# Probabilities times values with the values as stationary operand, in four column groups

**Profile.** The page is one execution under the profiler, slowest core; times in us unless marked ns, Lnnn a source line. Parts: engine busy times, 40 slices in busy tenths (PEclk is TensorE's granted clock), DMA queues, the critical chain, the costliest instruction groups (busy, mean ns, idle before and its releaser), DMA issues.

```text
span 855.4 us, 15537 instructions
## 1 busy us (share of the span) xinstructions
PE 752.2 (88%) x4270; PEld 607.6 (71%) x4271; DVE 512.1 (60%) x1611; ACT 254.7 (30%) x777; POOL 275.9 (32%) x275
## 2 busy tenths in 40 slices
PE   0779999996779999999997549999999998999996
PEld 0657777874658887888875427777777776888885
DVE  5165777675466566666662584444444447777775
ACT  3424444453114445444452002222222232000000
POOL 5114343331312231323311492960800005232230
PEclk9799999998889999999996679999999999999998
DMA  9540011110500001101200722753533223232232
GB/s 317 173 141 26 27 50 38 43 57 29 189 26 15 15 26 37 38 14 69 92 25 25 242 68 87 246 179 102 172 105 103 98 74 87 74 97 87 75 97 73
DMA packets 41026, 75.70 MB, mean 89 GB/s; under 512 B 7632, under 2 KB 13776, under 8 KB 40976
## 3 DMA queue, kind: packets, MB, share of 16 engines
q1 hardware_dynamic: 28224, 40.27, 14.7%
q0 software_dynamic: 7568, 25.43, 9.1%
q10 hardware_dynamic: 5184, 9.44, 3.0%
HBM read 48.65 MB, written 26.48 MB: 88 GB/s over the span
## 4 chain that ended last, share of the span: by engine, by line
PE 73%; DVE 8%; issue 7%; ACT 6%; SPq 2%; DMA 2%; POOL 1%; ACTq 0%; DVEq 0%; POOLq 0%
PE s_ps L911 12%; PE s_ps L947 9%; PE m_ps L781 7%; PE o_ps L845 6%; PE s_ps L806 6%; PE p_ps L837 6%; PE o_ps L964 5%; ACT probs L1024 5%; PE s_ps L775 4%; PE m_ps L931 3%; PE m_ps L775 3%; PE o_ps L931 3%; PE m_ps L690 3%; PE p_ps L690 2%; PE s_ps L721 1%
## 5 line engine op out<-in xcount | busy, mean ns | idle before, releaser
L1024 ACT ACTIVATE probs<-probs,neg_max 128x128 f32<-128x128 f32 (+1 forms) x256 | 113.6, 446 | 57.9 <-DVE neg_max L1238 57.8
L911 PE MATMUL s_ps<-big_r,q_r 128*128 x432 | 105.1, 399 | 0.8 <-DVE q_r L1414 0.6
L806 PE MATMUL s_ps<-big_r,q_r 128*128 128x512 f32 x288 | 95.1, 442 | 6.6 <-DVE bias_v L1193 5.5
L845 PEld LDWEIGHTS o_ps<-bias_v,p_sb 128*128 128x128 f32 x768 | 96.4, 196 | 3.4 <-DVE o_h L1262 2.3
L845 PE MATMUL o_ps<-bias_v,p_sb 128*128 128x32 f32 x768 | 97.8, 272 | 0.0
L911 PEld LDWEIGHTS s_ps<-big_r,q_r 128*128 128x128 f32 x432 | 81.0, 190 | 23.5 <-issue 7.1
L1238 DVE CUSTOM_DVE_ANT_0 probs<-s_ps,bias_v 128x128 f32<-128x128 f32 (+1 forms) x256 | 77.9, 354 | 31.0 <-PE s_ps L806 21.4
L621 POOL DMA_INDIRECT expert_in<-h_sb,slot_u x32 | 32.9, 1028 | 180.9 <-DVE slot_u L1298 176.0
L947 PE MATMUL s_ps<-big_r,q_r 128*128 128x512 f32 x336 | 80.2, 394 | 2.6 <-DVE big_r L1343 1.9
L837 PE MATMUL p_ps<-ident,probs 128*128 128x128 f32 x384 | 62.4, 287 | 16.2 <-ACT probs L1024 14.5
L947 PEld LDWEIGHTS s_ps<-big_r,q_r 128*128 128x128 f32 x336 | 62.0, 188 | 16.1 <-DVE big_r L1343 2.7
(11 more groups left out here) (228 smaller groups left out, 1328.2 us busy)
## 6 DMA issues: line engine op xcount, KB each, us to landing
expert_out<-probs ACTq DMA_DIRECT2D x36, 256.0 KB, 2.0
big<-in_L_ffn_routed_w_dram SPq DMA_DIRECT2D x12, 512.0 KB, 7.4
big<-in_L_ffn_routed_w_dram POOLq DMA_DIRECT2D x12, 512.0 KB, 5.7
x_sb<-expert_in SPq DMA_DIRECT2D x19, 256.0 KB, 2.6
xn<-expert_in SPq DMA_DIRECT2D x19, 256.0 KB, 2.9
x_sb<-in_x_dram SPq DMA_DIRECT2D x17, 256.0 KB, 2.6
big<-in_mask_BxSxS_bk_dram SPq DMA_DIRECT2D x4, 1024.0 KB, 10.3
out_dram<-acc SPq DMA_DIRECT2D x16, 256.0 KB, 2.0
```

The source lines that it names most:

```text
L806: ins = nc.tensor.matmul(bank[n % width.banks].rearrange("p (h k) -> p h k", h=width.hpg), q_part[i][:, h0 // 4 * P:(h0 // 4 + 1) * P], k_ ...
L845: ins = nc.tensor.matmul(o_ps[:, h * DH:(h + 1) * DH], p_sb[n % 2][:, k * P:(k + 1) * P], vals[width][:, tile_k * D + h * DH:tile_k * D + ...
L911: ins = nc.tensor.matmul(bank[k], row_part[k][i][:, c * P:(c + 1) * P], big_r[:, ds(at[k] + (ring_at[j] + c * 2 * F), 2 * F)], start=c == ...
L1024: nc.scalar.activation(p, p, ACT.Exp, bias=neg_max[:, s:s + 1], scale=-1.0, accum_out=row_sum[:, s:s + 1]).then_inc(exp_ok, 1)
```

**Timings so far.**

| what | value |
|---|---|
| time, median of 3 runs | 857.64 us (857.4 to 862.64) |
| span of the profiled execution, first to last instruction | 855.4 us |
| PE busy | 752.2 us (88%) |
| DVE busy | 512.1 us (60%) |
| ACT busy | 254.7 us (30%) |
| chain that ended last | PE 73%, DVE 8%, issue 7%, ACT 6% |
| of it, PE o_ps L845 (`pv`) | 6% |
| 280 to 340 us (width TWO), PE busy | 59.25 of 60 us |
| 100 to 150 us (width ONE), PE busy | 47.52 of 50 us |

**Computes.**

```python
Q = einsum(x_norm, Wq) + bq; K = einsum(ctx, Wk) + bk; V = einsum(ctx, Wv) + bv   # float32
scores = einsum('bhqd,bhkd->bhqk', Q, K) * 32 ** -0.5
scores = where(mask, -inf, scores)
A = softmax(scores, axis=-1)
out = einsum('bhqk,bhkd->bhqd', A, V).transpose(0, 2, 1, 3).reshape(2, 1024, 512)
x = x + einsum('btd,od->bto', out, Wo) + bo
```

**Patch.**

`pv` takes the values of one head (128 keys x 32 columns) as the stationary operand and the turned probabilities (128 keys x 128 queries) as the moving one, so the result stands turned, with four heads side by side on the partitions. `o_turn` is gone. The softmax factors must now be turned too: VectorE writes them out as 128x512 (`norm_wide`), TensorE turns that by four float32 matmuls against the identity (`spread`), ScalarE copies it to `norm_sb`, and VectorE multiplies with it in `o_norm`. For width TWO the four products of a chunk are issued in the order 0, 2, 1, 3. The hunks with declarations alone are left out.

```diff
--- before.py
+++ after.py
@@ -86,6 +86,7 @@
         self.scored = SCORED // self.groups
         self.turned = TURNED // self.chunks
         self.kv = max(1, 2 // ktiles)
+        self.issue = (0, 2, 1, 3) if ktiles == 2 else (0, 1, 2, 3)
     def pairs(self, chunk):
@@ -105,28 +106,28 @@
 STEPS = {
-    ONE: """new scores 2, next x_turn, new p_turn 1, new pv 0, new keep, old o_turn,
+    ONE: """new scores 2, next x_turn, new p_turn 1, new pv 0, new keep,
             new scores 3, old o_proj, new exp 2, new p_turn 2, new pv 1, new exp 3, old h_norm,
             next q_proj, next q_rest, next mask_rest, new p_turn 3, old h_turn, new pv 2, next scores 0, next exp 0,
-            old router, next scores 1, new sums, new pv 3, next exp 1, new o_norm, next p_turn 0, old rank""",
-    TWO: """new scores 3, new p_turn 1, new exp 2, new scores 4, new pv 0, old o_turn,
+            old router, next scores 1, new sums, new pv 3, new spread, next exp 1, new o_norm, next p_turn 0, old rank""",
+    TWO: """new scores 3, new p_turn 1, new exp 2, new scores 4, new pv 0,
             new p_turn 2, new pv 1, new keep, old o_proj, new exp 3,
             new scores 5, new p_turn 3, next x_turn, new pv 2, new exp 4,
             new scores 6, new p_turn 4, next q_proj, new pv 3, new exp 5, old h_norm,
             new scores 7, new p_turn 5, next q_rest, next mask_rest, new pv 4, new exp 6,
             next scores 0, new p_turn 6, old h_turn, new pv 5, new exp 7,
             next scores 1, new p_turn 7, old router, new pv 6, next exp 0,
-            next scores 2, next p_turn 0, new sums, new pv 7, next exp 1, new o_norm, old rank""",
+            next scores 2, next p_turn 0, new sums, new pv 7, new spread, next exp 1, new o_norm, old rank""",
     WIDE: "new x_turn, new q_proj, "
           + ", ".join(f"new scores {g}, new exp {g}, " + ", ".join(f"new p_turn {WIDE.cpg * g + c}, new pv {WIDE.cpg * g + c}" for c in range(WIDE.cpg))
                       for g in range(WIDE.groups))
-          + ", new sums, new o_norm, new o_turn, new o_proj, new h_norm, new h_turn, new router, new rank",
+          + ", new sums, new spread, new o_norm, new o_proj, new h_norm, new h_turn, new router, new rank",
 }
-ENTRY = """next x_turn, next kv_turn 0, old o_turn, next kv_turn 1, next q_proj, next q_rest, old o_proj, next mask_rest,
+ENTRY = """next x_turn, next kv_turn 0, next kv_turn 1, next q_proj, next q_rest, old o_proj, next mask_rest,
            old h_norm, next kv 0, old h_turn, old router, next kv 1, old rank,
            next scores 0, next exp 0, next scores 1, next exp 1, next p_turn 0, next scores 2"""
-OLD_ALONE = "old o_turn, old o_proj, old h_norm, old h_turn, old router, old rank, old rows_end"
+OLD_ALONE = "old o_proj, old h_norm, old h_turn, old router, old rank, old rows_end"
 def steps(order, tiles):
@@ -220,6 +221,7 @@
         row_sum = sb("row_sum", [P, H + 8])
         seen = sb("seen", [P, H])
         norm = sb("norm", [P, H])
+        norm_wide = o_t
         logits = sb("logits", [P, E])
         top = sb("top", [P, 8])
         top_at = sb("top_at", [P, 8], U32)
@@ -335,6 +337,7 @@
         bank = [s_ps[:, i * 512:(i + 1) * 512] for i in range(4)]
         q_bank = {ONE: bank[2], TWO: m_ps[:], WIDE: m_ps[:]}
         r_bank = {ONE: bank[3], TWO: m_ps[:], WIDE: m_ps[:]}
+        n_bank = {ONE: bank[2], TWO: bank[3], WIDE: m_ps[:]}
         mask_in, weights_in, small_in, shared_in = [sem(f"mask_in{i}") for i in range(2 * B)], [sem(f"weights_in{i}") for i in range(4)], sem("small_in"), sem("shared_in")
@@ -755,19 +758,20 @@
                             pe.wait_ge(slot_ok, BASE + t)
                         elif first:
                             pe.wait_ge(max_ok, BASE + H * t)
+                            pe.wait_ge(spread_ok, BASE + t)
                         elif width is TWO and "old" in tiles:
                             pe.wait_ge(ln2_step, 3 * tiles["old"] + 1)
                         else:
                             pe.wait_ge(q_ok, 4 * t)
+                            pe.wait_ge(spread_ok, BASE + t - 1)
                         turn(q_to, xn).then_inc(x_turned, 1)
-                    if step == "o_turn":
-                        pe.wait_ge(o_ok, BASE + t + 1)
-                        if width is TWO or "new" not in tiles:
-
-                            pe.wait_ge(slot_ok, BASE + t)
-                            if "new" in tiles:
-                                pe.wait_ge(q_ok, 4 * (tiles["new"] + 1))
-                        turn(m_ps, o_h).then_inc(o_turned, 1)
+                    if step == "spread":
+
+                        pe.wait_ge(norm_step, 4 * (t + 1))
+                        for c in range(DC):
+                            ins = nc.tensor.matmul(n_bank[width][:, c * P:(c + 1) * P], norm_wide[:, c * P:(c + 1) * P], ident[:],
+                                                   start=True, stop=True)
+                        ins.then_inc(norm_ps, 1)
                     if step == "q_proj":
                         pe.wait_ge(xt_ok, t + 1)
                         for o in range(DC):
@@ -776,7 +780,12 @@
                                                        x_t[:, c * P:(c + 1) * P], start=c == 0, stop=c == DC - 1)
                         ins.then_inc(q_ps, 1)
                     if step == "o_proj":
-                        pe.wait_ge(ot_ok, t + 1)
+                        pe.wait_ge(o_ok, BASE + t + 1)
+                        if width is TWO or "new" not in tiles:
+
+                            pe.wait_ge(slot_ok, BASE + t)
+                            if "new" in tiles:
+                                pe.wait_ge(q_ok, 4 * (tiles["new"] + 1))
                         for c in range(DC):
                             ins = nc.tensor.matmul(m_ps[:], o_t[:, c * P:(c + 1) * P], wo_t[:, c, :],
                                                    start=c == 0, stop=c == DC - 1)
@@ -802,6 +811,9 @@
                             if not first:
                                 pe.wait_ge(max_ok, BASE + H * t + h0 - (width.banks - 1) * width.hpg)
+                            if width is TWO and n == width.banks - 1:
+
+                                pe.wait_ge(spread_ok, BASE + t)
                             for i, j in PRODUCTS:
                                 ins = nc.tensor.matmul(bank[n % width.banks].rearrange("p (h k) -> p h k", h=width.hpg),
                                                        q_part[i][:, h0 // 4 * P:(h0 // 4 + 1) * P],
@@ -841,9 +853,11 @@
                         if n == 0:
                             pe.wait_ge(o_ok, BASE + t)
-                        for k, (h, tile_k) in enumerate(width.pairs(n)):
-                            ins = nc.tensor.matmul(o_ps[:, h * DH:(h + 1) * DH], p_sb[n % 2][:, k * P:(k + 1) * P],
+                        for k in width.issue:
+                            h, tile_k = width.pairs(n)[k]
+                            ins = nc.tensor.matmul(o_ps[h % 4 * DH:(h % 4 + 1) * DH, h // 4 * P:(h // 4 + 1) * P],
                                                    vals[width][:, tile_k * D + h * DH:tile_k * D + (h + 1) * DH],
+                                                   p_sb[n % 2][:, k * P:(k + 1) * P],
                                                    start=tile_k == 0, stop=tile_k == width.ktiles - 1)
                         if n == width.chunks - 1:
                             ins.then_inc(attended, 1)
@@ -984,7 +998,7 @@
         @block.scalar
         def _(act):
-            for s in y_out:
+            for s in (spread_ok, *y_out):
                 act.sem_inc(s, BASE)
             act.wait_ge(g_zero, 1)
@@ -1009,9 +1023,11 @@
                     if step == "x_turn":
                         act.wait_ge(x_turned, BASE + t + 1)
                         nc.scalar.copy(x_t[:], bank[2] if first else q_bank[width]).then_inc(xt_ok, 1)
-                    if step == "o_turn":
-                        act.wait_ge(o_turned, t + 1)
-                        nc.scalar.copy(o_t[:], m_ps[:]).then_inc(ot_ok, 1)
+                    if step == "spread":
+                        act.wait_ge(norm_ps, t + 1)
+
+                        act.wait_ge(o_ok, BASE + t)
+                        nc.scalar.copy(norm_sb[:], n_bank[width]).then_inc(spread_ok, 1)
                     if step == "h_turn":
                         act.wait_ge(h_turned, t + 1)
                         nc.scalar.copy(h_t[:], m_ps[:]).then_inc(ht_ok, 1)
@@ -1255,12 +1271,14 @@
                         link(nc.vector.tensor_scalar(seen[:], neg_max[:, 0:H], -SCALE * UNSEEN, None, ALU.is_lt))
                         link(nc.vector.tensor_tensor(norm[:], row_sum[:, 0:H], seen[:], ALU.mult))
                         link(nc.vector.reciprocal(norm[:], norm[:]))
-                        nc.vector.tensor_tensor(norm[:], norm[:], seen[:], ALU.mult).then_inc(norm_step, 1)
+
+                        dve.wait_ge(o_proj_ps, t)
```

(15 more changed lines are left out.)

**Predicted.** TensorE's order of work was taken to bound the 16 attention tiles; +0.8 and some 0.5 us a tile in width TWO and +0.9 in ONE gave +17 at most, cut to +12: 869.5 us, predicted as 869, range 846 to 893.

**Effect.** Change in run time: +5.5%.

The changed kernel takes 910.17 us (median of 4 runs, 900.56 to 913.23) where the kernel before takes 859.88 us in the same comparison: a ratio of 1.055, with a 95% interval of 1.050 to 1.060. It is 50 us slower. The forecast was 869 us with a range of 846 to 893 us, so the sign was right and the size was not. The trace of the changed kernel is that of its fastest execution (900.56 us), so it shows less than the whole 50 us.

The account below looks back on a forecast made before the run.

Parts of the forecast that it names:

- the sign: Whole kernel: slower by over 1% at chance 0.55, within 1% at 0.18, faster by over 1% at 0.27.
- the seam delays the next turned block: At each tile seam, the new factor chain makes `p_turn` 1 start 3.8 us later in width TWO, 2.9 in ONE.
- The terms that the forecast lists: Seam chain: 0.7 us small operations, 0.69 wide write, 0.9 `spread`, 0.7 copy, 1.15 exp 1; from 134.22 in width ONE.
- ScalarE's lag: Width TWO: some 0.5 us more a tile because ScalarE then lags for exp 2.
- ScalarE's order (exp 1 behind the copy of the factors): At the seam, next exp 1 comes only after ScalarE's copy, takes 1.15 us, and is needed by `p_turn` 1.
- a shorter product and the dropped turn save 3.0 us a tile: Attention tiles: 0.36 us saved a chunk by overlapping neighbouring heads, plus 0.5 us a tile for dropping `o_turn`.
- +0.8 and 0.5 for the lag: Net for a width TWO tile: +3.8 - 7 x 0.36 - 0.5 = +0.8 us, some 0.5 more for ScalarE.
- +0.9: Net for a width ONE tile: +2.9 - 3 x 0.36 - 0.9 = +0.9 us.
- the ends of the batches and slack: Attention total: batch ends have no neighbour to delay and PE slack takes some, so +17 us at most becomes +12.
- The way that the forecast named for a faster kernel: `pv` chunks: four column groups fully side by side, 0.25 us a chunk, about 846 us; faster by over 1%: chance 0.27.
- Its 1.2 us a tile: Net gain of each width TWO tile if all four column groups run fully side by side.
- No overlap: `pv` product: without any overlap of the column groups the kernel would be near 900 us; no chance of its own.

Follow-up runs that it names:

- the swap alone: Kernel before with the product's operands swapped and no turning of the result; softmax factors left out, result multiplied by ones: 858.52 us, ratio 0.9985.

**Why the kernel became slower, and where the prediction failed.**

**The main cause.** The change puts a chain at each seam between two query tiles: VectorE writes the softmax factors wide, TensorE turns them, ScalarE copies them out. TensorE's list is executed strictly in order, so it stands still until the factors are there: 2.0 us in a tile with two key blocks, 3.1 us in one with a single block, 40.2 us in all. Moving only the step of the factors two places forward in the list took the time from 910.2 to 883.9 us, so 26 of the 50 us lost hang on where this step stands. Putting the whole chain into the old kernel, with the old product, took it from 861.2 to 941.8 us.

**The clock.** After some of these gaps the granted clock fell from 2.4 to 1.2 GHz, and the same eight matmuls took 2.08 instead of 1.16 us. With the gap filled by idle matmuls, and nothing else changed, the time was 896.6 us: the lower clock costs 13.6 us. In the Trainium skill, the page "TensorE: Matmul & The Clock Gate", in its section "Why this matters for your kernels", warns of throughput drops after idle gaps between bursts of matmuls. By that rule, the trace agrees for the longer gaps: every gap of 2.9 to 3.1 us was followed by the lower level. Two of the six gaps of 2.0 us were as well.

**The forecast that the seam delays the next turned block by 3.8 us in width TWO and 2.9 us in width ONE** was right: from the start of the sums to that block it took 4.26 us at full clock, where it had been 0.43 us, and 4.83 us, where it had been 1.82 us. (The terms that the forecast lists, added up from 134.22, end at 138.4 and not at its 138.9; the end that it gives is the one that fits.) In the tile's time the forecast was near too: on top of the swap alone, the seam cost 4.2 us a tile in width TWO, where 3.8 and 0.5 for ScalarE's lag were forecast, and 2.4 us in width ONE, where 2.9 was. The forecast held ScalarE's order (exp 1 behind the copy of the factors) responsible for the end of that delay. That was half of it: the exponentials and the scores which need the PSUM bank that the copy is emptying end within 0.03 us of each other. The scores wait 0.64 us for that bank, and the forecast had overlooked this wait. With exp 1 moved ahead of the copy, and the factors early, width TWO won 0.25 us a tile, and the whole kernel took 887.1 us beside 883.9.

**The forecast that a shorter product and the dropped turn save 3.0 us a tile in width TWO (7 x 0.36 and 0.5) and 2.0 us in width ONE** is the step that failed. With the swap alone, and the softmax factors left out, a tile became only 0.84 us shorter in width TWO and 0.43 us in width ONE, and the attention 11.4 us in all. It was wrong in two ways.

The smaller one is the size in width TWO. A chunk of the product went from 0.81 to 0.56 us there and to 0.35 us in width ONE, and the turn ahead of it grew from 0.43 to 0.53 us. So 0.15 us a chunk were free in width TWO, not 0.36; in width ONE it was 0.36, as forecast. A chunk of width TWO holds two heads with two key blocks each, so only two of the four column groups are in use. Four passes then follow each other in a group, at the 0.12 us a pass of the old trace an estimate of 0.47 us, and in width ONE two passes, 0.23 us. Both measured times lie about 0.1 us above; no run varied the number of groups alone. In the Trainium skill, the page "TensorEngine Tiling (Array Packing)", in its section "Key Properties", says that changing the tiling mode drains TensorE; the longer turn, by 0.10 us, agrees with that, though no run tells a drain from another cause.

The larger error is that the forecast booked the saving as time. With the swap alone TensorE's busy time fell by 1.65 us a tile in width TWO and by 2.1 us in width ONE, and half and four fifths of that came back as idle time. Its waits for ScalarE's exponentials doubled from 12.3 to 24.3 us. TensorE had been busy for 59 of 60 us, but ScalarE, which copies and exponentiates between one turned block and the next, had hardly less to do (12.0 and 11.5 us of a tile of width TWO). With the exponentials put ahead of the copies on ScalarE in width TWO, 0.27 us a tile came back, and TensorE waited for VectorE's queries instead; for width ONE the wait is read from the trace and no run moved it.

So the tile of width TWO is +4.2 for the seam and -0.84 for the swap, +3.3 us in all (30.08 - 26.77), where the forecast had +0.8 and 0.5 for the lag. The tile of width ONE is +2.4 and -0.43, +2.0 us, where it had +0.9.

**The terms of the total.** Eight tiles at +3.3 and eight at +2.0 are 42 us. The forecast took 5 us off for the ends of the batches and slack, and that was about right: with the gaps filled the attention ended 35.9 us later than in the kernel before, about 6 us less than the 42. It had no term for the clock, which is 13.6 us; 36 and 14 are the 50 us that were measured. Of the 38 us that the forecast missed, some 30 are the saving that was booked and did not come, and 14 the clock; the smaller terms took the rest back.

**The way that the forecast named for a faster kernel**, full overlap of four column groups at 0.25 us a chunk, did not happen: the chunk took 0.35 us at best. And even without any seam the attention won only 11.4 us. (Its 1.2 us a tile counts eight chunks; with the seven that the forecast counts itself it is 0.6.) No overlap, at about 900 us, was named as well. The time came out near it, but not by it, as the products did get shorter.

**What stays open.** With the factors early the kernel is still 22.7 us slower than before (883.9 to 861.2 us). TensorE idles 24.5 us ahead of the turned factors there, and works about 16 us on them; which part of it would go if VectorE had them ready in every tile was not tried. Open is also why the same kind of gap lowered the clock at some seams and not at others.

**What to carry to other kernels.**

A busy share of 99% doesn't say that time saved on that engine is time won: look how far behind the next chain in the loop is, and book the saving only up to there. A small step that goes VectorE, TensorE, ScalarE at the seam of a pipeline can cost nearly its whole latency if its consumer's list is in order (4.2 of 4.3 us here in width TWO); place the first link so early that TensorE never meets it. And price a gap of TensorE twice, once as idle time and once for the lower clock of the matmuls that follow.

**What the runs showed of the hardware.**

- A chunk of eight float32 passes of 128 columns each took 0.35 us from start to start with four heads in four column groups, and 0.56 us with two heads of two accumulated blocks. By the 0.12 us of a pass in a full array, eight in a row would be about 0.94 us (an estimate from the rows of the q projection). In the Trainium skill, the page "TensorE: Matmul & The Clock Gate", in its section "Measured speedup vs the span model", gives 2.38 times for three column tiles; 0.94 / 0.35 is 2.7 times here for four.
- A turn of four blocks ahead of products in the column form took 0.53 us to the next start, ahead of products in the full form 0.43 us.
- In the changed kernel the granted clock fell to the lower level after every gap of 2.9 to 3.1 us and after two of the six gaps of 2.0 us; in the old kernel with the seam added it fell after gaps of 1.3 to 1.7 us too. Seventeen or 26 turns of the identity in the gap were enough to keep it at 2.4 GHz at the seams between two tiles of a batch.
- How long the lower level lasted differed: in the old kernel with the seam added it was 3 us after one seam and over 13 us after the next, and the tiles took 31.80 us at a granted clock of 0.93 and 36.20 us at 0.83.
